# Two-network graph kernel: destination rows of the gated layer's first four tiles gathered while layer B drains, eight output buffers in B

**Trace summary.** The page is one execution under the profiler, slowest core; times in us unless marked ns, Lnnn a source line. Parts: engine busy times, 40 slices in busy tenths (PEclk is TensorE's granted clock), DMA queues, the critical chain, the costliest instruction groups (busy, mean ns, idle before and its releaser), DMA issues.

```text
span 1454.7 us, 32656 instructions
## 1 busy us (share of the span) xinstructions
PE 1298.0 (89%) x7761; PEld 1015.1 (70%) x7761; DVE 1143.7 (79%) x4244; ACT 883.9 (61%) x1864; POOL 923.7 (63%) x958
## 2 busy tenths in 40 slices
PE   1599999999789999999982899999999999999983
PEld 0487777777668787777762677777777777777762
DVE  5365665665559999999992299999999999999996
ACT  0133333333337777777783478877778888777865
POOL 5577777777477777777745777666666666666200
PEclk9999999999999999999995999999999999999996
DMA  5476666666478888888854566666666666666531
GB/s 78 129 214 206 203 204 205 203 204 206 146 233 247 267 274 266 273 266 269 267 186 124 176 185 204 207 210 206 205 207 193 206 199 197 205 205 206 163 127 64
DMA packets 208617, 292.20 MB, mean 201 GB/s; under 512 B 47242, under 2 KB 93136, under 8 KB 208566
## 3 DMA queue, kind: packets, MB, share of 16 engines
q1 hardware_dynamic: 165558, 229.09, 46.9%
q0 software_dynamic: 30400, 62.37, 17.8%
q10 hardware_dynamic: 12608, 0.20, 0.6%
HBM read 201.92 MB, written 89.60 MB: 200 GB/s over the span
## 4 chain that ended last, share of the span: by engine, by line
PE 44%; DVE 21%; issue 11%; DMA 11%; POOL 6%; ACT 4%; DVEq 1%; SPq 1%; ACTq 0%; POOLq 0%
PE bank L816 5%; DMA x<-outt 5%; PE bank L879 5%; DVE stats L532 5%; POOL xsrc L1066 4%; DMA xsrc<-in_x,index 4%; PE bank L868 4%; PE bank L835 4%; PE bank L854 4%; PE bank L824 3%; PE bank L913 3%; PE bank L892 3%; PE bank L819 2%; ACT outt L952 2%; DVE sel L525 2%
## 5 line engine op out<-in xcount | busy, mean ns | idle before, releaser
L952 ACT ACTIVATE outt<-ysum,off,rstd 128x128 f32<-128x128 f32 x784 | 322.4, 485 | 80.3 <-DMA x<-outt 66.9
L1066 POOL DMA_INDIRECT xsrc<-h,index x270 | 267.5, 991 | 95.6 <-issue 70.2
L1066 POOL DMA_INDIRECT xsrc<-in_x,index x270 | 256.2, 949 | 94.2 <-issue 70.1
L1066 POOL DMA_INDIRECT esrc<-x,index x196 | 188.1, 960 | 170.6 <-DVE index L516 88.1
L525 DVE TENSOR_SCALAR sel<-consts,dst_local 128x188 f32<-128x188 f32 (+6 forms) x1026 | 284.4, 317 | 0.6 <-issue 0.2
L816 PE MATMUL bank<-sel,xsrc 128*128 128x188 f32 (+6 forms) x1368 | 226.4, 305 | 51.8 <-DMA xsrc<-in_x,index 34.0
L816 PEld LDWEIGHTS bank<-sel,xsrc 128*128 128x128 f32 x1368 | 205.7, 192 | 59.8 <-issue 55.9
L1066 POOL DMA_INDIRECT edst<-x,index x196 | 193.6, 988 | 59.7 <-issue 59.7
L532 DVE BATCH_NORM_STATS2 stats<-ysum 128x6 f32<-128x256 f32 x588 | 222.5, 420 | 5.0
L967 ACT ACTIVATE hid<-bank,col_b1a 128x512 f32<-128x512 f32 x98 | 67.4, 688 | 229.5 <-PE bank L824 229.5
L636 DVE COPY hT<-bank 128x512 f32<-128x512 f32 x98 | 67.8, 692 | 137.7 <-PE bank L819 137.7
(11 more groups left out here) (134 smaller groups left out, 2476.3 us busy)
## 6 DMA issues: line engine op xcount, KB each, us to landing
xin<-in_x SPq DMA_DIRECT2D x98, 256.0 KB, 3.6
xin<-h SPq DMA_DIRECT2D x98, 256.0 KB, 3.3
xres<-in_x SPq DMA_DIRECT2D x98, 256.0 KB
xin<-x SPq DMA_DIRECT2D x98, 256.0 KB, 4.1
h<-outt SPq DMA_DIRECT2D x97, 256.0 KB
x<-outt SPq DMA_DIRECT2D x97, 256.0 KB
out_dram<-outt SPq DMA_DIRECT2D x97, 256.0 KB, 2.2
xsrc<-msgs SPq DMA_DIRECT2D x342, 64.0 KB
```

Source lines behind the costliest of these rows:

```text
L952: last = a.activation(outt[u % SLOTS][:, j, :], value[:, j, :], ACT.Identity, bias=ln["off"][:, c:c + 1], scale=ln["rstd"][:, c:c + 1])
L1066: g.indirect_dma_start(dest, None, rows, bass.IndirectOffsetOnAxis(ap=index, axis=0)).then_inc(done, 16)
```

**Old kernel.**

| what | value |
|---|---|
| time, median of 3 runs | 1455.69 us (1454.93 to 1458.73) |
| the profiled execution | 1456.56 us, its span in the trace 1454.7 us |
| busy, share of the span: TensorE matmul / VectorE / ScalarE / GpSimd | 89% / 79% / 61% / 63% |
| busy from 480 to 780 us (most of B): TensorE / VectorE / ScalarE / GpSimd | 270.15 / 274.82 / 220.23 / 207.00 us |
| granted TensorE clock, 480 to 780, 780 to 790, 790 to 820 us | 0.97, 0.50, 0.84 |

**Computes.**

```python
# N = 50000 nodes, D = 128, E = 25000 edges sorted by dst, everything float32
def gin_conv(x, src, dst, W1, b1, W2, b2):
    agg = segment_sum(x[src], dst, num_segments=N)
    return relu((x + agg) @ W1 + b1) @ W2 + b2

h = relu(gin_conv(x, src, dst, W1a, b1a, W2a, b2a))          # layer A
h = relu(gin_conv(h, src, dst, W1b, b1b, W2b, b2b))          # layer B
e = layernorm(x + h)                                         # end of layer B: x1
gate = e[src] @ Ws + bs + e[dst] @ Wd + bd + a @ Wa + ba     # layer C, a = edge_attr_128
msg  = sigmoid(gate) * (e[src] @ Wm + bm)
agg  = segment_sum(msg, dst, num_segments=N)
upd  = silu(concat([e, agg]) @ W1 + b1) @ W2 + b2
out  = layernorm(e + layernorm(e + upd) * gamma + beta)
```

**Change tried.** Layer B gets eight output buffers, each with a semaphore of its own; A and C keep four (A and C use the first four of the same eight). Layer C's tile indices get buffers of their own, and VectorE fills the first four before layer B begins. GpSimd, when it has issued B's last gather, waits until 88 of the 98 groups are stored, gathers the destination rows of C's first four tiles (16 indirect DMAs), waits for the rest of the stores, and gathers the source rows of those tiles (16 more). Later tiles are gathered as before. A new column of constants (`floors`) makes the kernel take its general path when an edge of the first four tiles could lie beyond the first 88 groups. The core of the diff:

```diff
+EARLY_GROUPS = 88
+EARLY_NODES = EARLY_GROUPS * GROUP
...
+        if first >= EARLY_NODES:
+            floors[n] = UNITS * TILE
...
-        outt = [sb(f"outt{u}", [P, J, D]) for u in range(SLOTS)]
+        outt = [sb(f"outt{u}", [P, J, D]) for u in range(BODY)]
+        tile_index = [sb(f"tile_index{u}", [P, 2, J], I32) for u in range(UNITS)]
...
-        B = {**layer_sems("b", GIN + " y stats chain normed"), "res": slot_sems("b_res", BODY),
+        B = {**layer_sems("b", GIN + " y stats chain normed", outs=BODY), "res": slot_sems("b_res", BODY),
...
+        def stores_before(r, u, outs):
+            return r * (BODY // outs) + u // outs
...
+            step(v.tensor_tensor(early[:], first[:], floors_part, ALU.is_lt))
+            step(v.tensor_tensor(over[:], over[:], early[:], ALU.add))
...
-                v.tensor_copy(index[tile[1]][:], tile_nodes[:, :, bass.ds(unit_number(*tile) * J, J)]).then_inc(C["index"], 1)
+                v.tensor_copy(tile_index[tile[1]][:], tile_nodes[:, :, bass.ds(unit_number(*tile) * J, J)]).then_inc(C["index"], 1)
...
             def begin_c(C):
-                for q in range(UNITS):
-                    stage_tile((0, q), C)
                 build((0, 0), C)
...
+                dve.wait_ge(s_tiles, 16 * 4)
+                for q in range(UNITS):
+                    stage_tile((0, q), C)
                 gin(B)
-                dve.wait_ge(s_tiles, 16 * 4)
                 layer_ended(B, lambda: begin_c(C))
...
-                if not isinstance(r, int) or number(r, u) >= SLOTS:
-                    act.wait_ge(L["stored"][u % SLOTS], (slot_uses(r, u) - 1) * 16)
+                if not isinstance(r, int) or number(r, u) >= L["outs"]:
+                    act.wait_ge(L["stored"][u % L["outs"]], stores_before(r, u, L["outs"]) * 16)
...
-            def gather_tile(tile, C):
+            def gather_ends(tile, C, c, nodes):
                 pool.wait_ge(C["index"], unit_upto(*tile))
                 pool.sem_inc(pool_turn, 1)
                 s = tile[1]
-                for rows, idx in ((esrc, src_idx), (edst, dst_idx)):
-                    for j in range(J):
-                        by_index(rows[s][:, j, :], C["x"], idx[s][:, j:j + 1], C["gathered"][s])
+                rows = (esrc, edst)[c]
+                for j in range(J):
+                    by_index(rows[s][:, j, :], nodes, tile_index[s][:, c, j:j + 1], C["gathered"][s])
+
+            def gather_first_tiles(B, C):
+                for s in range(B["outs"]):
+                    pool.wait_ge(B["stored"][s], 16 * len(range(s, EARLY_GROUPS, B["outs"])))
+                for q in range(UNITS):
+                    gather_ends((0, q), C, 1, x1[0:EARLY_NODES, :])
+                rows_stored(pool, B)
+                for q in range(UNITS):
+                    gather_ends((0, q), C, 0, x1)
+
+            def gather_tile(tile, C):
+                for c in range(2):
+                    gather_ends(tile, C, c, x1)
...
-                        run_units(pool, lambda r, u: gather_tile((r, u), C), 0, 0)
+                        run_units(pool, lambda r, u: gather_tile((r, u), C), 0, 0, begin=UNITS)
...
-                    if L is not C:
-
+                    if L is B and not B["any"]:
+                        gather_first_tiles(B, C)
+                    elif L is not C:
                         rows_stored(pool, L)
```

More of the change, by code:

```diff
@@ L93, in constants @@
     limits = np.full(BLOCKS * P, AFTER_LAST, np.float32)
+    floors = np.zeros(BLOCKS * P, np.float32)
     for n, (first, last, pair) in enumerate(span_nodes()):
@@ L102, in constants @@
     limits_by_part = limits.reshape(BLOCKS, P).T
+    floors_by_part = floors.reshape(BLOCKS, P).T
     local = (J * np.arange(WIDTH // J)[None, :] + np.arange(J)[:, None]).reshape(-1)
     local = np.broadcast_to(local, (P, WIDTH))
-    return np.ascontiguousarray(np.concatenate([rows, by_part, ends_by_part, limits_by_part, local, np.eye(P)], 1).astype(np.float32))
+    return np.ascontiguousarray(np.concatenate([rows, by_part, ends_by_part, limits_by_part, floors_by_part, local, np.eye(P)], 1).astype(np.float32))
 def pair_constants():
@@ L112, in pair_constants @@
     return np.ascontiguousarray(np.concatenate([follows, spare], 1).astype(np.float32))
-CONST_COLS = BLOCKS * P + 3 * BLOCKS + WIDTH + P
+CONST_COLS = BLOCKS * P + 4 * BLOCKS + WIDTH + P
 def gnn_kernel(nc, t, out):
@@ L149, in gnn_kernel @@
         limits_part = consts[:, o:o + BLOCKS]
+        o += BLOCKS
+        floors_part = consts[:, o:o + BLOCKS]
         o += BLOCKS
@@ L264, in gnn_kernel, with layer_sems @@
         v_setup, pe_setup, pool_setup, pool_turn = sem("v_setup"), sem("pe_setup"), sem("pool_setup"), sem("pool_turn")
-        def layer_sems(name, names):
-            return {"name": name, **sems(name, names), "in": slot_sems(f"{name}_in", BODY),
-                    "gathered": slot_sems(f"{name}_gathered"), "stored": slot_sems(f"{name}_stored")}
+        def layer_sems(name, names, outs=SLOTS):
+            return {"name": name, "outs": outs, **sems(name, names), "in": slot_sems(f"{name}_in", BODY),
+                    "gathered": slot_sems(f"{name}_gathered"), "stored": slot_sems(f"{name}_stored", outs)}
         GIN = "index built agg hT mm1 hid mm2 out"
         A = {**layer_sems("a", GIN + " y"), "x": x, "w1": weights["W1a"], "b1": bias["b1a"], "w2": weights["W2a"], "norm": False, "any": False, "no": 0}
-        B = {**layer_sems("b", GIN + " y stats chain normed"), "res": slot_sems("b_res", BODY),
+        B = {**layer_sems("b", GIN + " y stats chain normed", outs=BODY), "res": slot_sems("b_res", BODY),
              "x": h1, "w1": weights["W1b"], "b1": bias["b1b"], "w2": weights["W2b"], "b2": brow_bf["b2b"], "norm": True, "any": False, "no": 1}
-        C = {"name": "c", **sems("c", "index built edgeT edges logits gatemm half msgT msgmm msg xT xTs sumT aggT w1 hid w2 y "
+        C = {"name": "c", "outs": SLOTS, **sems("c", "index built edgeT edges logits gatemm half msgT msgmm msg xT xTs sumT aggT w1 hid w2 y "
                                       "stats chain normed w wb y2 stats2 out"),
@@ L326, in member, with run_units @@
             return (pair[0], 2 * pair[1] + i)
-        def run_units(eng, step, lead, lag):
+        def run_units(eng, step, lead, lag, begin=0):
             first = max(1, -(-lag // UNITS))
             last = (PAIRS - 1 - lead) // UNITS
-            for n in range(-lead, first * UNITS):
+            for n in range(begin - lead, first * UNITS):
                 step(n // UNITS, n % UNITS)
@@ L381, in rows_stored @@
         def rows_stored(eng, L):
-            for s in range(SLOTS):
-                eng.wait_ge(L["stored"][s], 16 * len(range(s, GROUPS, SLOTS)))
+            for s in range(L["outs"]):
+                eng.wait_ge(L["stored"][s], 16 * len(range(s, GROUPS, L["outs"])))
         def tile_no(L, t):
@@ L672, in step @@
                         dve.wait_ge(L["normed"], upto(*biased))
-                        s = biased[1] % SLOTS
+                        s = biased[1]
                         v.tensor_tensor(outt[s][:], outt[s][:], beta[:].to_broadcast([P, J, D]), ALU.add).then_inc(L["out"], 1)
@@ L951, in normed @@
                     c = n * PAIR + (u % 2) * J + j
-                    last = a.activation(outt[u % SLOTS][:, j, :], value[:, j, :], ACT.Identity, bias=ln["off"][:, c:c + 1], scale=ln["rstd"][:, c:c + 1])
+                    last = a.activation(outt[u % L["outs"]][:, j, :], value[:, j, :], ACT.Identity, bias=ln["off"][:, c:c + 1], scale=ln["rstd"][:, c:c + 1])
                 if J - 1 in rows:
@@ L1176, in _, with store @@
             sp.dma_start(b2a[:], t["L0_gnn_b2a"].partition_broadcast(P).rearrange("p (o f) -> p o f", o=1)).then_inc(s_wt, 16)
-            def store(target, r, u):
-                rows = outt[u % SLOTS]
+            def store(L, target, r, u):
+                rows = outt[u % L["outs"]]
                 if isinstance(r, int) and number(r, u) == GROUPS - 1:
@@ L1191, in step @@
                         sp.wait_ge(L["out"], upto(*group))
-                        store(target, *group).then_inc(L["stored"][group[1] % SLOTS], 16)
+                        store(L, target, *group).then_inc(L["stored"][group[1] % L["outs"]], 16)
                 for g in range(ahead):
@@ L1262, in step_c @@
                         sp.wait_ge(C["out"], upto(gr, gu))
-                        store(out, gr, gu).then_inc(C["stored"][gu % SLOTS], 16)
+                        store(C, out, gr, gu).then_inc(C["stored"][gu % SLOTS], 16)
             def edge_sums(L):
```

**Predicted.** GpSimd's gathers were taken to set the pace at C's start and to leave little to gain in B. 8.2 us there plus 3 in B made 11.2 us off 1455.7: 1444.5 us, between 1434 and 1450.

**Effect.** Change in run time: -0.82%.

| | before | after |
|---|---|---|
| time, median of the runs compared | 1456.08 us (4 runs) | 1443.41 us (4 runs, 1441.8 to 1447.48) |
| ratio | | 0.9918, 95% interval 0.9895 to 0.9941 |
| the profiled execution | 1456.56 us, span 1454.7 us | 1441.8 us, span 1439.8 us |
| B: its first gather to C's first source gather | 379.4 us | 375.0 us |
| lead: C's first source gather to tile 0's first transpose | 11.5 us | 6.5 us |

The kernel became faster by 0.8%, 11.9 us of 1456 (8.6 to 15.3 by the interval). The profiled execution after the change is the fastest of its four, so its span fell by more, 14.9 us; layer B began 1.0 us later in it. First the kernel before, the timeline rows that were not yet shown: B's first and last gather, tile 0, the matmuls of tile 0's messages, tile 4.

The account below looks back on a forecast made before the run.

Parts of the forecast that it names:

- Tile 0 complete four gathers sooner, 5.0 us: Start of C: with 16 destination gathers moved into GpSimd's idle stretch, tile 0 is complete four gathers sooner, 5.0 us.
- Waits ahead of tiles 1 to 3 gone, 3.2 us: Start of C: TensorE's waits for destination rows, 0.59, 1.21 and 1.36 us ahead of tiles 1 to 3, should go, 3.2 us.
- a tile's own chain: Start of C: a tile then needs 5 us of GpSimd, and its TensorE, ScalarE and VectorE chain, over 9, takes over.
- Eight buffers, 3 us in B and not 12.7: B: ScalarE's 59.8 us wait for stores goes, VectorE loses 12.7 us of it, but only 3 us are counted.
- GpSimd hardly rests in B: B: GpSimd's 270 gathers with 0.30 us between them take 349 of 363 us, so 3 us are counted there.
- the busiest engine: B: VectorE was called the busiest; if it holds B after all, the time is nearer 1434 us.
- mostly in the drain: B: the 3 us counted there were to come mostly from the drain.
- TensorE is full behind the opening, so the gain lasts: C behind its start: TensorE is full, so the 8.2 us gained at the start should last.
- The sum: Whole kernel: 8.2 us at C's start plus 3 in B, 11.2 us off 1455.7, so 1444.5 us.
- The way to slower: B: stores crowd the gathers; 0.07 us more on each of 270 gives 19 us, near 1463 us; slower had chance 0.03.

**Why the prediction came true, and which term of it was too small.**

**The cause of the outcome.** The gain comes from the opening of layer C. There GpSimd needed eight gathers of 1.25 us for each tile before TensorE could start it; with half of them done in the 28.9 us in which GpSimd had waited for B's last store, the time from C's first source gather to tile 4 fell from 56.1 to 43.4 us. With the early gathers and only four output buffers the kernel ran at 0.9926 of the time before (0.9907 to 0.9945), 10.8 us; with the eight buffers and no early gathers at 0.9982 (0.9971 to 0.9993), 2.6 us.

**Tile 0 complete four gathers sooner, 5.0 us: right.** From C's first source gather to tile 0's first transpose it took 11.51 us before and 6.50 after, 5.0 less.

**Waits ahead of tiles 1 to 3 gone, 3.2 us: right in kind, too small.** The waits went, all three, but the stretch from tile 0 to tile 4 fell by 7.6 us, from 44.55 to 36.94. This term was mis-sized because a tile's own chain was held to take over 9 us once the rows are there: that length was read off tiles whose twelve transposes ran at a granted clock of 0.50 and took 2.6 us. With no wait ahead of them TensorE had 1.00, the twelve took 1.3 us, and the chain of tiles 1 and 2 took 7.5 us. So the wait cost twice: the idle time itself, 3.2 us, and the slow start behind it, 1.3 us in each of tiles 1 and 2 and at most 1.0 in tile 3 (from its first transpose to tile 4's it took 13.8 us before and 12.9 after). Together that is 6.8 of the 7.6.

The Trainium skill, page "TensorE: Matmul & The Clock Gate", section "HAM oscillation — how this bites in real kernels", describes a loop in which the wait for DMA in each turn is longer than the turn's work, so that every turn starts at the lower clock. This case's trace agrees in the outcome: 0.50 over the transposes of tiles 1 to 3 in the kernel before, which had waited for their rows, 1.00 after, where they had not. It differs in the condition: these waits took 0.59 to 1.36 us, less than a tile's work, which kept TensorE busy for 6.3 us between tile 0's first transpose and its messages.

**Which of the two is the cause.** The clock alone is not. The kernel before with idle matmuls that held its clock at 1.00 over these transposes ran at 0.9997 of its time (0.9984 to 1.001): tile 3 still waited for its rows and started 41.9 us after C's first gather, against 42.2. And with the destination rows of tile 0 alone gathered early, the head start was there in full and the opening from tile 0 to tile 4 took 44.9 us, waits and a clock of 0.50 to 0.59 included; the whole change ran at 0.9918, that run at 0.9952. The gathers of tiles 1 to 3 had to move for the clock to come along.

**Eight buffers, 3 us in B and not 12.7: right.** ScalarE's 59.8 us of waiting for stores vanished and VectorE's wait for ScalarE fell from 12.7 to 3.9 us; with the buffers alone the time fell by 2.6 us. The reason given, that GpSimd hardly rests in B, held: its 270 gathers with 0.30 us between them make 348.2 of the 350.5 us from B's first gather to the end of its last already before the change. With 98 of them left out B ran 18 us shorter than in the changed kernel, and with VectorE's work cut from 249 to 235 us in a stretch of 260 it did not run shorter at all. VectorE was not the busiest engine there, as the prediction had it: from 480 to 740 us it was busy 244.6 us before the change and TensorE 251.7; neither set the pace. That the 3 us would lie mostly in the drain, between B's last gather and its last store, is not shown: GpSimd idled 28.9 us there before and 27.1 with the buffers alone, but 25.8 in the run with idle matmuls, which has four buffers too.

**TensorE is full behind the opening, so the gain lasts: right in that it lasts.** From tile 4's first transpose to the end the kernel took 622.8 us before and 623.8 after. That TensorE sets the pace there was not tried, and it does not do so alone: with less VectorE work in B and C, the time from tile 0's first transpose to the end fell from the changed kernel's 660.8 to 646.1 us.

**The sum.** 11.2 us were forecast and 11.9 measured by the ratio. That they agree so closely is in part luck, for the terms do not: the trace has 4.4 + 5.0 + 7.6 = 17.0 us in the three stretches, and gives back 1.0 in C and 1.0 in a layer A that the change does not touch. The run of that trace was the fastest of four; the two halves of the change, measured apart in more runs, add up to 13.4. All of these lie within the interval of the measured gain, 8.6 to 15.3 us, but for the 17.0 before what is given back.

**The way to slower did not come.** The stores were to crowd the gathers; B's mean gather took 991 ns before and 985 after.

**What to carry to other kernels.**

Where an engine stands idle at a passage between stages and is the slowest right behind it, look for the part of its next work that does not need the whole stage behind it; in this kernel the 28.9 us before the first gather had room for 16 of them. When a wait ahead of short bursts of TensorE is to go, price the burst at the clock that it will have without the wait, not at the one that the trace shows. A long wait that an extra buffer removes, here 59.8 us of ScalarE, is worth only what it delays the engine that paces the stage, here 2.6 us: add up the busy time and the issue gaps of every engine first.

**What the runs showed of the hardware.**

- The granted clock fell to 0.50 in gaps between tiles that were not long: with 1.66 us of idle for the messages, a burst, and 0.59 us more for the rows, tile 1 started at 0.50; with 1.60 us and no second wait, in the changed kernel, or 1.65 us, with the early gathers alone, it started at 1.00.
- Held up by idle matmuls until 2.11 us before tile 0, the clock still fell during that tile: it was 1.00 from 750 to 784.6 us and 0.58 over the twelve transposes, of which the last eight took 1.06 us for four, as without the idle work. Ahead of tile 3 the idle work left 0.88 us of waiting, and that tile ran at 1.00.
- An indirect gather of 128 rows of 512 B occupied GpSimd for 0.94 us with 0.30 us to the next, 1.25 us of pitch, and the rate of these issues bounded a whole layer: 270 of them in 348 us of B in the changed kernel, while from 480 to 740 us VectorE and TensorE were each 96% busy and looked like the limit.
